# Cross stage of a decoder block: order of score copies, slot copy, inverse transform's end and last tile

## The diff under test

Four orders change, and the semaphores with them: two score copies and the slot copy go ahead of the exponential on ScalarE; on GpSimd the forward transform goes behind the second cut, the products behind the third, and the inverse's tail (`finished`) into the next tile, with its scratch in `fw`; a semaphore `halved` tells that the head has read `fz`; after the loop the second-last tile's film comes ahead of the last two `attn`, and the last slot goes behind the first REST product.

```diff
@@ sync, after the loop
             sp.dma_start(ig, idft4).then_inc(ig_in, 16)
-            store_y(slot_job(TILES), TILES)
...
             load_rest(2)
+            store_y(slot_job(TILES), TILES)
@@ tensor
                 if t == TILES:
-                    pe.wait_ge(fo_copied, TILES - 1)
+                    pe.wait_ge(fo_copied, TILES)
...
-                    at_least(pe, slot_copied, slots(t + 1))
+                    at_least(pe, slot_copied, slots(min(t + 1, TILES - 1)))
...
+            film(TILES - 2, 1)
             attn(LAST - 1)
-            film(TILES - 2, 1)
             attn(LAST)
-            slot(TILES)
             for k in range(KV3):
                 context(TILES - 1, k)
             film(TILES - 1, 0)
...
             rest_forward(0)
             film(TILES - 1, 1)
+            slot(TILES)
@@ scalar
-                    at_least(act, v_ready, g - NCB)
+                    at_least(act, halved, g - NCB)
...
                 below(j + 1)
                 if t + 1 < TILES:
                     copy_s(t + 1, 0, 0)
+                if t + 1 < TILES:
+                    copy_s(t + 1, 0, 1)
                 weigh(j + 1)
                 diagonal(j + 1)
-                if t + 1 < TILES:
-                    copy_s(t + 1, 0, 1)
                 if t:
                     copy_u(t - 1)
 
                 below(j + 2)
                 if t + 1 < TILES:
                     copy_s(t + 1, 0, 2)
-                weigh(j + 2)
                 if slot_job(t) is not None:
                     copy_slot(t)
-                diagonal(j + 2)
                 if t + 1 < TILES:
                     copy_s(t + 1, 0, 3)
+                else:
+                    copy_fi(TILES - 2)
+                weigh(j + 2)
+                diagonal(j + 2)
+            copy_fo(TILES - 2)
             below(LAST)
-            copy_fi(TILES - 2)
             weigh(LAST)
             diagonal(LAST)
-            copy_fo(TILES - 2)
-            copy_slot(TILES)
             copy_a(TILES - 1)
...
             copy_rest(0)
             copy_fo(TILES - 1)
+            copy_slot(TILES)
@@ gpsimd
                     pool.wait_ge(k_out, 16 * NCB)
+                    at_least(pool, v_ready, g - NCB)
...
                 idft8_head(pool, fs, fw[:], fz[:], ft[:])
+                pool.sem_inc(halved, 1)
...
-                tmp = fz[:, 0, 0:4].rearrange("p (i r) c -> p i r c", r=2)
+                tmp = fw[:, 0, 0:4].rearrange("p (i r) c -> p i r c", r=2)
...
                 if t > 1:
                     modulate(t - 2)
+                    store_mod(t - 2)
                 cut(j)
-                if t > 1:
-                    store_mod(t - 2)
+                if ready and not of_kernel(ready):
+                    finished(t - 1)
+                cut(j + 1)
                 if job is not None:
                     transform(t)
-                cut(j + 1)
+                cut(j + 2)
                 if job is not None and not of_kernel(job):
                     convolved(t)
-                cut(j + 2)
-                if job is not None and not of_kernel(job):
-                    finished(t)
                 if t < NCB:
                     skip(t)
-            cut(LAST)
             modulate(TILES - 2)
             store_mod(TILES - 2)
+            cut(LAST)
+            finished(TILES - 1)
             modulate(TILES - 1)
```

More of the change, by code:

```diff
@@ L968, in cross @@
          dve_step, dft_in, fb_in, kd_in, kb_in, skipped, f_done, f_copied, slot_done, slot_copied, f_step, spec_ready,
-         prod_ready, v_ready, fb_ready, g_in, ig_in, rf_done, rf_copied, r_step, rk_read, rv_ready, ri_done,
+         prod_ready, halved, v_ready, fb_ready, g_in, ig_in, rf_done, rf_copied, r_step, rk_read, rv_ready, ri_done,
          ri_copied) = [
@@ L975, in cross @@
                 "dve_step dft_in fb_in kd_in kb_in skipped f_done f_copied slot_done slot_copied f_step spec_ready "
-                "prod_ready v_ready fb_ready g_in ig_in rf_done rf_copied r_step rk_read rv_ready ri_done "
+                "prod_ready halved v_ready fb_ready g_in ig_in rf_done rf_copied r_step rk_read rv_ready ri_done "
                 "ri_copied").split()]
@@ L1655, in _ @@
                 job = forward_job(t)
+                ready = t and forward_job(t - 1)
                 masked_identity(t)
```

## The computation

```python
scores = jnp.einsum('bthd,bghd->bhtg', Q, K) / np.sqrt(DH)      # 4 heads, 1024 x 2048
topv, topi = jax.lax.top_k(scores, K_TOP)                        # 32 largest of each row
probs = jax.nn.softmax(topv, axis=-1)
attn_mean = zeros_like(scores).at[bi, hi, ti, topi].set(probs).mean(axis=1)
c_t = attn_mean @ V
scale_in, shift_in = split(c_t @ W_film_in + b_film_in, 2)
x = layernorm(x_text) * (1.0 + mod_gate * scale_in) + mod_gate * shift_in
y = s4d(x, ...)                                                  # long convolution by FFT
scale_out, shift_out = split(c_t @ W_film_out + b_film_out, 2)
y = y * (1.0 + mod_gate * scale_out) + mod_gate * shift_out
```

## Where the time went without the edit

| what | us |
|---|---|
| time, median of 3 (lowest to highest) | 4802.67 (4802.39 to 4808.14) |
| profiled execution, its own time | 4804.69 |
| its span in the trace | 4802.7 |
| busy: PE / DVE / ACT / POOL | 4064.0 / 3799.6 / 2066.0 / 2187.5 |
| first row search of the cross stage starts | 984.5 |

### Its profile

The page is one execution under the profiler, slowest core; times in us unless marked ns, Lnnn a source line. Parts: engine busy times, 40 slices in busy tenths (PEclk is TensorE's granted clock), DMA queues, the critical chain, the costliest instruction groups (busy, mean ns, idle before and its releaser), DMA issues. The chain is left out here.

```text
span 4802.7 us, 70845 instructions
## 1 busy us (share of the span) xinstructions
PE 4064.0 (85%) x28066; PEld 2950.6 (61%) x28066; DVE 3799.6 (79%) x4097; ACT 2066.0 (43%) x3816; POOL 2187.5 (46%) x2260
## 2 busy tenths in 40 slices
PE   8999994669899888988898889874889898998984
PEld 6777771346666566666666666664666666666652
DVE  5666667689999999999999999954557676676767
ACT  3333431134555545554454445421345454454543
POOL 1111114625555378777877787730334233342320
PEclk9999997758889889999999999987999999999996
DMA  2111115230001101111111211034421111111101
GB/s 88 47 48 51 47 43 196 46 104 30 31 32 40 61 29 36 47 62 34 34 38 43 64 31 38 29 106 161 138 74 57 35 57 57 52 50 50 53 22 38
DMA packets 214589, 276.01 MB, mean 57 GB/s; under 512 B 96659, under 2 KB 144403, under 8 KB 210224
## 3 DMA queue, kind: packets, MB, share of 16 engines
q1 hardware_dynamic: 196850, 216.91, 14.9%
q0 software_dynamic: 17408, 54.56, 3.1%
HBM read 186.44 MB, written 84.98 MB: 57 GB/s over the span
## 5 line engine op out<-in xcount | busy, mean ns | idle before, releaser
L1592 POOL TENSOR_TENSOR c_s<-c_s,c_z 128x2048 f32<-128x2048 f32 x128 | 580.1, 4532 | 549.7 <-ACT c_z L1370 546.3
L1913 PE MATMUL f_p_g<-f_hT,f_w 128*128 128x128 f32 x4096 | 534.1, 294 | 66.7 <-ACT f_gT L2013 52.2
L1533 DVE MAX8 c_top<-c_z 128x8 f32<-128x2048 f32 x256 | 585.0, 2285 | 4.4
L1534 DVE MATCH_REPLACE8 c_z<-c_top,c_z 128x2048 f32<-128x2048 f32 x256 | 582.6, 2276 | 0.0
L1913 PEld LDWEIGHTS f_p_g<-f_hT,f_w 128*128 128x128 f32 x4096 | 522.7, 209 | 87.2 <-ACT f_gT L2013 55.1
L1251 PE MATMUL c_p_m<-c_wf,c_uT 128*128 128x512 f32 x768 | 415.0, 683 | 189.1 <-ACT c_yb L1424 165.5
L1180 PE MATMUL c_p_a<-c_diag,c_s 128*128 128x128 f32 x4096 | 491.8, 279 | 40.5 <-ACT c_diag L1384 40.5
L1180 PEld LDWEIGHTS c_p_a<-c_diag,c_s 128*128 128x128 f32 x4096 | 480.4, 195 | 62.0 <-ACT c_diag L1384 50.2
L1921 PE MATMUL f_p_o<-f_w,f_gT 128*128 128x512 f32 x1024 | 481.8, 592 | 0.0
L1378 ACT ACTIVATE c_s<-c_s,c_nb 128x2048 f32<-128x2048 f32 x128 | 256.4, 2003 | 448.4 <-POOL c_s L1592 448.3
L1251 PEld LDWEIGHTS c_p_m<-c_wf,c_uT 128*128 128x128 f32 x768 | 162.4, 220 | 411.5 <-issue 406.1
(11 more groups left out here) (362 smaller groups left out, 7655.0 us busy)
## 6 DMA issues: line engine op xcount, KB each, us to landing
mod_out<-c_fo POOLq DMA_DIRECT2D x32, 512.0 KB, 2.9
f_mr<-mod_out SPq DMA_DIRECT2D x32, 512.0 KB, 4.7
p_ct<-in_ctxT SPq DMA_DIRECT2D x16, 768.0 KB, 5.0
c_vals<-in_ctx SPq DMA_DIRECT2D x4, 3072.0 KB, 11.7
c_kb<-kspec SPq DMA_DIRECT2D x22, 512.0 KB, 3.3
a_xt<-in_xT SPq DMA_DIRECT2D x32, 256.0 KB, 3.1
a_xr<-in_x SPq DMA_DIRECT2D x32, 256.0 KB, 2.6
x<-a_out POOLq DMA_DIRECT2D x32, 256.0 KB, 2.5
```

The source lines that it names most:

```text
L1533: st.link(v.max(best[n], work))
L1534: st.link(v.match_replace(work, best[n], work, NEG))
L1592: pool.tensor_tensor(row, row, low, ALU.subtract).then_inc(cut_ready, 1)
L1913: last = mm(p_g[:, f % 8, :], w1[:, k, f * P:(f + 1) * P], hT[:, k * P:(k + 1) * P], start=(k == 0 and f % 4 == 0), stop=(k == KD - 1 and ...
```

## Timing with the edit

The kernel now needs 1.0% less time.

The changed kernel takes 4756.32 us (median of 4 runs, 4751.20 to 4759.64), the kernel before 4805.41 us beside it (4 runs, 4802.39 to 4809.94): a ratio of 0.9896, 95% interval 0.9879 to 0.9913, so faster by 1.0%. The profiled execution has a span of 4754.5 us.

The account below looks back on a forecast made before the run. VectorE was taken to bound the kernel where the change acts; 45 us in the loop plus 6 us behind it minus 1 us for the slot's return made 50 us, predicting 4752 us, range 4745 to 4763.

Parts of the forecast that it names:

- VectorE bounds the loop, and the whole wait goes: Loop: VectorE's passes keep their length and all its waits for score copies vanish, 22 of 2.1 us, 45 us.
- The slot and fourth copies stood behind the late exponential: ScalarE in the loop: both copies came after an exponential idling 8.99 us for GpSimd's cut, so VectorE started 2.12 us late.
- The feared opposite: Loop: GpSimd work before the next tile's first cut delays second-pair copies, 2.5 us in 22 tiles, 55 us; slower: 0.02.
- The first term: Behind the loop, before the first rest pass: 4 us from slot product and copy, 2 us from film product less later cut.
- the return: Behind the loop: the slot comes back between the first two rest blocks, estimated to lose under 1 us.

## Afterwards

### Why the prediction was right, and where its mechanism was not

**The main cause.** The kernel became faster (4756.32 against 4805.41 us, ratio 0.9896) because the waits of VectorE for a score copy left its loop of row searches, which took 2161.1 us before and 2117.5 after, 43.6 us less. In each of 21 tiles VectorE had stood still some 2.1 us (44.3 us in all), since on ScalarE the slot copy and the fourth score copy stood behind an exponential. In the tile below the exponential waited 8.99 us for a cut, GpSimd's subtraction, which came only after 13.15 us of convolution products and the head of the inverse transform; its 2.00 us started at 2461.14, and both copies and TensorE's film product stand behind it:

```profile
2463.05 0.58 ACT L1424 ACTIVATE c_yb<-c_p_m 128x512 f32<-128x512 f32 x1
...
2463.77 4.57 PE L1251 MATMUL c_p_m<-c_wf,c_uT 128*128 128x512 f32 x6 [7.80 <-ACT c_yb L1424]
2463.82 1.07 ACT L1360 ACTIVATE c_s<-c_p_s 128x512 f32<-128x512 f32 x2
```

**"VectorE bounds the loop, and the whole wait goes" was right.** It was predicted that VectorE's passes keep their length and that 45 us of waits vanish. None of them was left after the change. The term was 1.4 us too large: a 22nd wait was counted as a 22nd tile, and was the first row of the stage (0.91 us), which the change does not touch. (22 waits of 2.1 us would make 46.2 us; the sum went on with 45. A row has seven passes, four MAX8 and three MATCH_REPLACE8 of about 2.3 us each, and not the eight of the prediction; its 16.5 us a row are right.)

**"The slot and fourth copies stood behind the late exponential" was right, but the late exponential held two ways, not one.** The prediction followed only the fourth copy to VectorE. The waits of TensorE in the loop before show the other way, its film product waiting for the slot copy, 155.0 us in 20 tiles; after the change 0.8 us of it are left, in one tile. The line of before:

```profile
PE c_p_m L1251 <- ACT c_yb L1424: 155.0, 20, 7.8
```

The film product stands on TensorE ahead of the weighted sum and the score products of the next tile's second pair of rows. With the fourth copy alone moved, the kernel took 4804.8 us (0.9997 of before, 0.9988 to 1.0007): the stop of 2.1 us left the first pair of rows and came back in full at the second. With the slot copy and the second score copy moved instead, and the fourth left, the kernel took 4787.8 us in one run: each stop shrank to 1.4 us and the loop by 14.7 us. With slot copy and fourth copy moved together and nothing else, the kernel took 4755.3 us (0.9889 of before), as fast as the whole change.

**GpSimd's half of the change is enough too, and not needed.** With GpSimd's order alone (the cut ahead of the products, the inverse's tail a tile later) and ScalarE's order as before, the kernel took 4763.8 us (0.9910) and the loop 2117.3 us: the exponential was then early enough to make no score copy late for VectorE, though TensorE's film product still waited 40.0 us in 14 tiles for the slot copy. Either half takes the whole wait, and the second one adds nothing to the loop, which is at VectorE's own 16.54 us a row.

The Trainium skill, "PSUM — Partial Sum Buffer", section "Engine vs sequencer instructions", states that the queues of ScalarE, VectorE and GpSimd are strict first in, first out. The trace agrees for ScalarE: the copies of 0.58 and 1.07 us, whose products on TensorE had ended by about 2456, came after the exponential that waited 8.99 us in front of them.

**The feared opposite did not come.** The strongest way to a slower kernel was that the products, now ahead of the next tile's first cut, make the second pair's copies late by 2.5 us a tile. No wait for a score copy is left in the loop after the change, nor with GpSimd's order alone, apart from the first row's.

**Behind the loop the gain was 2.9 us, not 5.** From the end of the last search to the next stage the kernel took 159.2 us before and 156.3 after. The prediction counted 6 us ahead of VectorE's first pass of the rest blocks: 4 for the last slot's product and copy, which leave the chain to that pass, and 2 for an earlier film product, less a last cut that now waits for modulation. Under 1 us was to be given back at the second rest pass.

The first term came out as a sum: that pass came 6.6 us sooner behind the last search (49.2 against 55.8). That is in part luck, since parts that were not priced took their share: the last cut starts 7.75 us behind the end of the last search, where it had been 2.96; the last weighted sum took 2.1 us longer (5.81 against 3.73), and the context products 2.4 us less (10.96 against 13.32). With the two ScalarE copies moved in the loop and nothing else, the pass came 8.6 us sooner (47.2), although the slot still stood in the chain: the film product had held TensorE idle for 10.55 us until the last slot copy inside the loop, and that copy was one of the two. There the last cut starts 2.35 us behind the last search. The lines are of the changed kernel, with the modulation ahead of the cut, and of the kernel with the two copies alone:

```profile
3104.27 1.26 POOL L1605 TENSOR_TENSOR c_xo<-c_xl,c_fi 128x512 f32<-128x512 f32 x1 [0.26 <-POOL c_ft L864]
...
3108.33 4.51 POOL L1593 TENSOR_TENSOR c_s<-c_s,c_z 128x2048 f32<-128x2048 f32 x1
```

```profile
3105.21 4.51 POOL L1592 TENSOR_TENSOR c_s<-c_s,c_z 128x2048 f32<-128x2048 f32 x1 [1.35 <-ACT c_z L1370]
```

What was mis-sized is the return: VectorE waits 3.71 us ahead of the second rest pass, where it had not waited at all before. At the lengths that the slot's product and the forward product behind it had before, 3.68 and 7.31 us, the wait would have been about 0.3 us by estimate. The windows of these two after the change (length, then busy time and count of PE, PEld, DVE, ACT and POOL, granted clock, DMA share, GB/s) show what they met:

```profile
3154.50:3159.40 4.90, 4.89 (x33) 4.90 (x34) 4.87 (x4) 0.00 (x0) 0.54 (x1) 0.75 0.26 108
3159.20:3168.80 9.60, 9.60 (x67) 9.60 (x68) 7.60 (x11) 0.62 (x2) 0.00 (x0) 0.76 0.31 84
```

The products took 4.91 and 9.54 us at a granted clock of 0.75 and 0.76, and TensorE first waited 1.11 us for ScalarE's copy of the film. Before the change both ran at a granted clock of 1.00. In shorter stretches after the change the granted clock is 1.00 up to 3156.5, 0.50 from 3157.5 to 3162 and 1.00 again from 3164. Still, the slot's new place pays: with the slot put back ahead of the contexts the piece behind the loop was 4.7 us longer, in one profile of each kernel. The rest of the new order there does not: with the two ScalarE copies moved and the code behind the loop left as it was, that piece took 152.6 us, 3.7 less than in the change. Which step of the new order costs this was not run apart; the traces point to the last cut, which in the changed kernel comes 5.4 us later behind the last search (7.75 against 2.35). The medians of these two kernels do not tell them apart (4755.3 and 4756.3 us).

**What stays open.** The two pieces account for 46.5 us, and the loop began 1.4 us sooner, in a part that the change does not touch; the spans differ by 48.2 us and the medians by 49.1, while the runs of the changed kernel spread over 8 us (4751.2 to 4759.6). So it is in part luck that 50 us were forecast and 49.1 measured: of the forecast terms 46.5 us came. The two ScalarE copies alone (4755.3) and GpSimd's order alone (4763.8) differ by 8.5 us, as much as their pieces behind the loop in the profiles (152.6 and 161.1 us), while their loops are alike (2117.4 and 2117.3).

### What to carry to other kernels

When the bounding engine waits a little in each turn of a loop, follow the late instruction to everything that is queued behind it, on every engine, before pricing a fix: here one late exponential held a short copy for VectorE and another for TensorE. Freeing the first alone (4804.8 us) gained nothing, freeing the second and the second score copy without the first (4787.8 us in one run) gained about a third of the loop's waits, and freeing both (4755.3 us) gained all. Short copies whose inputs are ready belong ahead of a long instruction that waits for a third engine; or the third engine's long work goes behind what is waited for; one of the two is enough.

### What the runs showed of the hardware that was not expected

The same products took different times on TensorE in these kernels, and this decided several microseconds of the serial part. After an idle time of 11.49 us the last weighted sum took 5.81 us in the changed kernel, at a mean granted clock of 0.64, where the same product took 3.73 us in the kernel before, at 1.00. The context products took 13.32, 12.54 and 10.96 us in the kernel before, in the changed kernel with the slot put back, and in the changed kernel, with the granted clock at 0.81, 0.87 and 1.00:

```profile
3115.20:3121.00 5.80, 5.78 (x32) 5.62 (x32) 0.00 (x0) 0.00 (x0) 3.31 (x10) 0.64 0.00 0
3123.00:3134.10 11.10, 10.96 (x96) 10.79 (x96) 0.00 (x0) 0.02 (x1) 0.00 (x0) 1.00 0.44 78
```

These are windows of the changed kernel, with the columns as above. Length times granted clock is nearly the same in each case (3.7 us for the weighted sum, 10.8 to 11.0 us for the contexts), so the clock accounts for the differences. In stretches of 1 us the first window has a granted clock of 0.50 from 3115.2 to 3119.2 and of 1.00 from 3120.2: it starts at the lower of two levels and ends at the higher. The Trainium skill, "TensorE: Matmul & The Clock Gate", section "What's actually happening", gives these two levels as 1.2 GHz and 2.4 GHz. What made the contexts start at the lower level in two kernels and not in the third was not tested; the idle time just ahead of them was 2.55 us in those two and 2.06 us in the third.
